# Per-batch gram products: two batches per matmul in two column halves, or one batch per matmul in four column quarters

**Profile.** One profiled execution on the slowest core, in us unless ns is written; L12 is line 12 of the kernel. 1 busy time (PEld: TensorE's weight loads), 2 busy tenths in 40 slices (PEclk: granted clock), 3 DMA queues, 4 the chain that ended last, 5 costly groups with the idle time before them and its releaser, 6 DMA issues.

```text
span 172.4 us, 5655 instructions
## 1 busy us (share of the span) xinstructions
PE 129.2 (75%) x2584; PEld 118.9 (69%) x2584; DVE 73.2 (42%) x178; ACT 69.9 (41%) x153; POOL 3.7 (2%) x10
## 2 busy tenths in 40 slices
PE   0589797777889796957589978766979977797660
PEld 0579696666878695947479967656968966696550
DVE  4046263526118553614323726262624735263440
ACT  2043544353414735333262455335352543544420
POOL 1000000000001000000000100000000100000001
PEclk9999999999699999999979999999999999999955
DMA  5999999999999999999999999999999993000004
GB/s 173 427 443 420 427 430 420 424 433 414 414 382 417 423 399 418 424 414 436 424 411 436 421 402 409 421 411 437 410 411 430 423 359 151 13 4 0 4 2 167
DMA packets 5543, 59.85 MB, mean 347 GB/s; under 512 B 592, under 2 KB 592, under 8 KB 1552
## 3 DMA queue, kind: packets, MB, share of 16 engines
q1 hardware_dynamic: 4752, 56.63, 79.0%
q0 software_dynamic: 768, 2.88, 4.4%
HBM read 28.31 MB, written 31.19 MB: 345 GB/s over the span
## 4 chain that ended last, share of the span: by engine, by line
PE 64%; issue 13%; ACT 13%; DVE 3%; DMA 3%; POOLq 0%; DVEq 0%
PE gram_ps L168 33%; PE tr_ps L154 24%; PE tr_ps L181 7%; ACT gram L220 5%; ACT xT L206 5%; DMA tile_x<-in_x_dram 3%; ACT gram L215 3%; DVE pairs L237 2%; DVE gram L220 1%; POOLq L42 0%; DVE gram L215 0%; DVE xT L206 0%; DVEq L42 0%; DVEq L230 0%; POOLq L79 0%
## 5 line engine op out<-in xcount | busy, mean ns | idle before, releaser
L168 PE MATMUL gram_ps<-xT 128*53 128x52 f32 x2048 | 58.9, 215 | 27.7 <-ACT xT L206 15.6
L168 PEld LDWEIGHTS gram_ps<-xT 128*53 128x53 f32 x2048 | 54.6, 130 | 34.3 <-ACT xT L206 19.3
L154 PE MATMUL tr_ps<-ident,tile_x 128*128 128x128 f32 x432 | 58.4, 291 | 7.6 <-DMA tile_x<-in_x_dram 6.5
L206 ACT COPY xT<-tr_ps 128x512 f32<-128x512 f32 x64 | 39.0, 633 | 47.9 <-PE tr_ps L154 46.5
L154 PEld LDWEIGHTS tr_ps<-ident,tile_x 128*128 128x128 f32 x432 | 50.8, 149 | 9.9 <-issue 8.3
L206 DVE COPY xT<-tr_ps 128x384 f32<-128x384 f32 x64 | 34.4, 557 | 45.3 <-PE tr_ps L154 43.5
L215 DVE COPY gram<-gram_ps 117x416 f32<-117x416 f32 x16 | 9.4, 590 | 31.0 <-PE gram_ps L168 31.0
L215 ACT COPY gram<-gram_ps 117x416 f32<-117x416 f32 x16 | 8.1, 505 | 31.1 <-PE gram_ps L168 31.1
L220 DVE COPY gram<-gram_ps 26x416 f32<-26x416 f32 x32 | 18.7, 584 | 0.8
L181 PE MATMUL tr_ps<-ident,gram 117*128 117x117 f32 x104 | 15.0, 300 | 2.5 <-issue 1.7
L220 ACT COPY gram<-gram_ps 26x416 f32<-26x416 f32 x32 | 15.9, 496 | 0.7
(11 more groups left out here) (1 smaller groups left out, 0.1 us busy)
## 6 DMA issues: line engine op xcount, KB each, us to landing
out_dram<-tile_x SPq DMA_DIRECT2D x16, 1728.0 KB, 46.4
tile_x<-in_x_dram SPq DMA_DIRECT2D x15, 1728.0 KB, 22.5
out_dram<-pairs POOLq DMA_DIRECT2D x4, 702.0 KB, 13.3
tile_x<-in_x_dram SPq DMA_DIRECT2D x1, 896.0 KB, 5.6
tile_x<-in_x_dram SPq DMA_DIRECT2D x1, 832.0 KB, 7.1
```

The costliest lines, as they stand in the source:

```text
L154: last = nc.tensor.transpose(tr_ps[fill % 2][:, half, f - f0, :], tile_x[t % slots][:, f, :], ident[:])
L168: last = nc.tensor.matmul(gram_ps[u][HALF_ROW * h:HALF_ROW * h + half_rows, q, 0:half_cols], two.rearrange("p b f -> p (b f)")[:, 1:HALF * ...
L206: copy(xT[t % 2][:, :, f0:f1], tr_ps[fill % 2][:, me, 0:f1 - f0, :].rearrange("p f b -> p b f")).then_inc(tr_copied[fill % 2], 1)
```

**Timings so far.**

| what | value |
|---|---|
| median of 3 runs | 173.17 us (171.8 to 174.04) |
| the profiled execution | 174.23 us, its span 172.4 us |
| mean granted TensorE clock | 0.955 |
| TensorE busy | 129.2 us (75%) |
| VectorE, ScalarE busy | 73.2 us, 69.9 us |
| gram matmuls (L168) | 2048 instructions, idle before them 27.7 us, of it 15.6 for ScalarE's xT copy and 11.3 "issue" |
| transposes of tiles (L154) | 432 instructions |
| transposes of the turns (L181) | 104 instructions; in the chain 13 take 1.75 us |
| data moved | 59.85 MB, mean 347 GB/s |

**Reference program.**

```python
# r_embeddings: (2048, 27, 128) float32
interactions = jnp.einsum('bfd,bgd->bfg', embeddings, embeddings)
flat_interactions = interactions[:, _TRIU_I, _TRIU_J]   # np.triu_indices(27, k=1)
flat_embeddings = embeddings.reshape(B, -1)
return jnp.concatenate([flat_embeddings, flat_interactions], axis=1)
```

**Patch.** Each product now takes one batch, with 26 columns of weights and 26 moving columns, in one of the four 32-column quarters of the array; a unit of 16 groups of four batches fills one PSUM bank, and there are four such slots instead of two. A unit is evicted with one copy. On TensorE and in the copies the two transpose units of the next tile stand ahead of the gram unit, and the turn of the first four tiles stands ahead of the first gram unit of tile 4 of the round. The 16 tiles are processed in two rounds of 8 in a hardware loop on TensorE, VectorE and ScalarE; tile slots are 8 instead of 11, and SyncE's order of loads and stores is changed to match. The flat part's stores, the transposes and the turn's transposes keep their shapes; the copies of the turn are addressed by the new row layout.

```diff
-HALF_ROW = 64
+ROW = 32
+ROUND = 8
-X_SLOTS = 11
...
-    used = HALF_ROW + half_rows
+    used = (GROUP - 1) * ROW + firsts
...
+            for s in range(turns):
+                for t in range(SUPER * s, SUPER * (s + 1)):
+                    store(t)
+                for t in range(SUPER * s, SUPER * (s + 1)):
+                    load_again(ROUND + t)
+            for t in range(ROUND, tiles):
                 store(t)
...
                 for q in range(gram_unit):
-                    b0 = (u * gram_unit + q) * GROUP
-                    for h in range(GROUP // HALF):
-                        two = xT[t % 2][:, b0 + HALF * h:b0 + HALF * (h + 1), :]
-                        last = nc.tensor.matmul(gram_ps[u][HALF_ROW * h:HALF_ROW * h + half_rows, q, 0:half_cols],
-                                                two.rearrange("p b f -> p (b f)")[:, 1:HALF * feats],
-                                                two[:, :, 0:firsts], start=True, stop=True)
+                    for n in range(GROUP):
+                        one = xT[m % 2][:, (u * gram_unit + q) * GROUP + n, :]
+                        last = nc.tensor.matmul(gram_ps[slot][ROW * n:ROW * n + firsts, q, 0:firsts],
+                                                one[:, 1:feats], one[:, 0:firsts], start=True, stop=True)
                 last.then_inc(gram_filled, 1)
...
-            for u in range(units):
-                transpose_unit(0, u)
-            for t in range(tiles):
-                for u in range(gram_units):
-                    gram_products(t, u)
-                    if u == 0 and t > 0 and t % SUPER == 0:
-                        turn(t // SUPER - 1)
-                    if t + 1 < tiles:
-                        for v in (2 * u, 2 * u + 1):
-                            transpose_unit(t + 1, v)
-            turn(supers - 1)
+            with pe.Fori(0, rounds) as i:
+                for u in range(units):
+                    transpose_unit(i, 0, u)
+                for m in range(ROUND):
+                    for u in range(gram_units):
+                        if m + 1 < ROUND:
+                            for v in (2 * u, 2 * u + 1):
+                                transpose_unit(i, m + 1, v)
+                        if m == SUPER and u == 0:
+                            turn(i, 0)
+                        gram_products(i, m, u)
+                turn(i, 1)
...
                 copy(gram[0:used, t0:t0 + gram_unit, :],
-                     gram_ps[u][0:used, :, firsts:half_cols]).then_inc(block_copied[me], 1)
-                eng.wait_ge(block_copied[me], t + 1)
-                for h in range(GROUP // HALF):
-                    p0 = HALF_ROW * h
-                    last = copy(gram[p0:p0 + firsts, t0:t0 + gram_unit, :],
-                                gram_ps[u][p0:p0 + firsts, :, 0:firsts])
-                last.then_inc(gram_copied[u], 1)
+                     gram_ps[slot][0:used, :, 0:firsts]).then_inc(gram_copied[slot], 1)
```

More of the change, by code:

```diff
@@ L10 @@
 GROUP = 4
-HALF = 2
-HALF_ROW = 64
+ROW = 32
 SUPER = 4
+ROUND = 8
 BANK = 512
-X_SLOTS = 11
 def build(nc, x, out):
     batches, feats, dim = x.shape
-    assert dim == P and HALF * feats <= HALF_ROW and batches % (P * SUPER) == 0
+    assert dim == P and feats <= ROW and GROUP * ROW == P and batches % (P * ROUND) == 0
     flat = feats * dim
@@ L23, in build @@
     firsts = feats - 1
-    half_cols = HALF * firsts
-    half_rows = HALF * feats - 1
-    used = HALF_ROW + half_rows
+    used = (GROUP - 1) * ROW + firsts
     tiles = batches // P
-    supers = tiles // SUPER
+    rounds = tiles // ROUND
+    turns = ROUND // SUPER
     groups = P // GROUP
@@ L31, in build @@
     gram_units = 2
+    gram_slots = 2 * gram_units
     gram_unit = groups // gram_units
-    assert gram_unit * HALF_ROW == 2 * BANK
-    slots = min(X_SLOTS, tiles)
-    late = tiles - slots
+    assert gram_unit * ROW == BANK and rounds == 2 and turns == 2
     tr_cut = [(feats * u + units - 1) // units for u in range(units + 1)]
@@ L49, in build @@
         ident = sb("ident", [P, P])
-        tile_x = [sb(f"tile_x{s}", [P, feats, dim]) for s in range(slots)]
+        tile_x = [sb(f"tile_x{s}", [P, feats, dim]) for s in range(ROUND)]
         xT = [sb(f"xT{s}", [P, P, feats]) for s in range(2)]
         gram = sb("gram", [used, SUPER * groups, firsts])
-        pairs = [sb(f"pairs{s}", [P, GROUP, n_pairs]) for s in range(2)]
+        pairs = [sb(f"pairs{s}", [P, GROUP, n_pairs]) for s in range(turns)]
         tr_ps = [ctx.enter_context(nc.psum_tensor(f"tr_ps{s}", [P, 2, BANK // P, P], F32)) for s in range(2)]
-        gram_ps = [ctx.enter_context(nc.psum_tensor(f"gram_ps{s}", [P, gram_unit, HALF_ROW], F32)) for s in range(2)]
+        gram_ps = [ctx.enter_context(nc.psum_tensor(f"gram_ps{s}", [P, gram_unit, ROW], F32))
+                   for s in range(gram_slots)]
         ident_zero = sem("ident_zero")
         consts_ready = sem("consts_ready")
[L60 to L63, removed]
+        first_half = sem("first_half")
+        x_loaded = [sem(f"x_loaded{s}") for s in range(ROUND)]
+        x_stored = [sem(f"x_stored{s}") for s in range(ROUND)]
         tr_filled = sem("tr_filled")
@@ L66, in build, with tr_fill, wait_fill_copied @@
         gram_filled = sem("gram_filled")
[L67 to L73, removed]
+        gram_copied = [sem(f"gram_copied{s}") for s in range(gram_slots)]
+        pairs_free = [sem(f"pairs_free{s}") for s in range(turns)]
+        pairs_stored = [sem(f"pairs_stored{s}") for s in range(turns)]
+        def tr_fill(m, u):
+            return units * (m + (1 if 4 * m + u >= 4 * (SUPER + 1) + 2 else 0)) + u
         def turn_fill(s, u):
-            return units * min(SUPER * s + SUPER + 1, tiles) + units * s + u
-        def wait_fill_copied(eng, fill):
-            eng.wait_ge(tr_copied[fill % 2], 2 * (fill // 2 + 1))
+            return units * (ROUND + 1) + u if s else units * (SUPER + 1) + 2 + u
+        def wait_fill_copied(eng, i, fill):
+            eng.wait_ge(tr_copied[fill % 2], fills * i + 2 * (fill // 2 + 2))
         def halves(u):
@@ L93, in load @@
             def load(t):
-                sp.dma_start(tile_x[t % slots][:], rows(x, t)).then_inc(x_loaded[t % slots], 16)
+                sp.dma_start(tile_x[t % ROUND][:], rows(x, t)).then_inc(x_loaded[t % ROUND], 16)
             def store(t):
                 if t == 0:
[L98 to L101, removed]
+                    sp.wait_ge(first_half, 16)
@@ L102, in store, with load_again @@
+                sp.wait_ge(x_loaded[t % ROUND], 16 * (t // ROUND + 1))
                 dst = rows(out, t)[:, 0:flat].rearrange("p (f d) -> p f d", f=feats)
-                sp.dma_start(dst, tile_x[t % slots][:]).then_inc(x_stored[t % slots], 16)
-            for h in range(2):
+                sp.dma_start(dst, tile_x[t % ROUND][:]).then_inc(x_stored[t % ROUND], 16)
+            def load_again(t):
+                sp.wait_ge(tr_filled, tr_fill(t - ROUND, units - 1) + 1)
+                sp.wait_ge(x_stored[t - ROUND], 16)
+                load(t)
@@ L106, in _ @@
+            for h, landed in enumerate((first_half, x_loaded[0])):
                 f0, f1 = half_cut[h], half_cut[h + 1]
-                sp.dma_start(tile_x[0][:, f0:f1, :], x[0:P, f0:f1, :]).then_inc(first_half[h], 16)
-            for t in range(1, slots):
+                sp.dma_start(tile_x[0][:, f0:f1, :], x[0:P, f0:f1, :]).then_inc(landed, 16)
+            for t in range(1, ROUND):
                 load(t)
-            for t in range(late):
-                store(t)
[L112 to L122, removed]
+            for s in range(turns):
[3 more added lines that the diff above has]
+                    load_again(ROUND + t)
@@ L124, in _ @@
+            for t in range(ROUND, tiles):
+                store(t)
+            for s in range(turns):
+                sp.wait_ge(pairs_stored[s], 16 * rounds)
+            for s in range(ROUND):
+                sp.wait_ge(x_stored[s], 16 * rounds)
         @block.gpsimd
         def _(pool):
+            for s in range(2):
+                pool.sem_inc(tr_copied[s], 2)
+            pool.sem_inc(gram_filled, 2 * gram_units)
+            for s in range(turns):
+                pool.sem_inc(pairs_free[s], 1)
@@ L129, in _ @@
                                     pattern=[[-1, P]], channel_multiplier=1).then_inc(consts_ready, 1)
[L130 to L134, removed]
+            for i in range(rounds):
+                for s in range(turns):
+                    if i > 0:
+                        pool.wait_ge(pairs_stored[s], 16 * i)
+                        pool.sem_inc(pairs_free[s], 1)
+                    for u in (units - 2, units - 1):
+                        wait_fill_copied(pool, i, turn_fill(s, u))
+                    dst = out[bass.ds((turns * i + s) * P * SUPER, P * SUPER)].rearrange("(t b) n -> t b n", b=GROUP)
```

(90 more changed lines are left out.)

8 lines of the change are left out of this document (4 added, 4 removed).

**Forecast.** TensorE, not the transfers, was taken to set the pace: 3.2 + 2.7 + 0.9 + 2.0 = 8.8 us a tile, 141 for 16, plus 12 ahead, 8 behind and 4 for the seam: 165 us, range 148 to 205.

**Effect.** The kernel now needs 29.6% more time.

The changed kernel takes 224.91 us (median; 223.06 to 225.77) against 173.6 us for the kernel before, measured beside it: a ratio of 1.296, with a 95% interval of 1.283 to 1.310. It is slower by some 51 us. The kernel before took 170.2 to 174.2 us from execution to execution, so each experiment is given with its ratio to it where there is one.

What follows compares the result with a forecast made beforehand.

Steps and rivals of the forecast that it cites:

- the cost of an instruction packet: TensorE's instruction fetches: about 40 packets instead of 20, about 0.9 us exposed for each, taken as 2.0 us a tile.
- the sum: TensorE's time a tile: 3.2 transposes, 2.7 gram, 0.9 turn, 2.0 packets, 8.8 us; 165 us with ends and seam.
- The price of fully exposed fetches: Case where each TensorE instruction fetch is fully exposed at 2 us: about 190 us in all; no chance of its own.
- The gram passes: Gram on TensorE: 256 instructions a tile over four side-by-side quarters, 8 to 13 ns each, 2.1 to 3.3 us a tile.
- The strongest way to the other side: Rival for gram: 27 ns floor per instruction in any quarter, 6.9 us a tile, about 230 us; no chance of its own.
- The order: Transposes issued ahead of gram, with one copy instead of three, remove copy waits of about 2.7 us between gram runs.
- The seam: Between the two rounds of the loop: some 4 us added once.
- the ends: Time outside the tiles: 12 us ahead of the first gram and 8 us behind the last.

**Why the prediction was wrong.**

**The main cause.** The kernel got slower because the small products double TensorE's instructions for gram (from 2048 to 4096 matmuls, each with its weight load), and TensorE could not be fed with them. Its idle time without a visible cause rose from 14.0 to 75.2 us, in gaps in the middle of gram runs, mostly 254 to 256 instructions apart. From nearly every one of them it resumed 2.2 to 2.9 us after the start of a 16 KB packet of the instruction queue. With half of the products left out, everything else as changed, the packets fell from 38 to 22 and the time from 224.9 to 161.7 us, while gram's busy time fell by only 12.0 us; the idle time without a visible cause fell by 43.0. With the small products and the one copy alone put into the kernel before it took 220.5 us, against 172.4. The wait for a fetch is not recorded itself; it is read from the packets and from what the count of instructions does. The Trainium skill ("Runtime: NRT & Kernel Launch", section "Instruction fetch mechanics") says that an engine's sequencer streams instructions in 16 KiB blocks of 256, fetching the next while it executes the current one, and that crossing a block is mostly hidden. The block size agrees with this trace (0.62 MB in 38 packets); "mostly hidden" does not, at 75.2 us of 221.2 (6.0 of them at the seam of the loop).

**The step that failed: the cost of an instruction packet.** The prediction saw the gaps, named instruction fetches as their cause, foresaw about 40 packets, and priced each at 0.9 us exposed, 2.0 us a tile. Measured were 75.2 us for 38 packets, 2.0 us each or 4.7 us a tile: 43 us more than the sum held. The price of 0.9 us is worked out nowhere (the trace before has 14.0 us of such idle time for 20 packets, 0.7 each), and 40 packets at 0.9 are 2.25 us a tile, not 2.0. The error is of kind, not only of size: what a packet exposes is no constant. It is the time from packet to packet less the work that its 250 instructions hold. In the changed kernel, while the transfers ran at about 420 GB/s, TensorE resumed with a new packet every 6.1 to 6.8 us from 47 to 67 us; with the transfers over it was every 3.5 to 3.9 us. The packet took about 1 us in both; with full data queues it mostly started 3.6 to 4.4 us after TensorE had resumed from the last gap, with empty ones mostly 1.0 to 1.4 us after it. What holds it back in between is not recorded. The kernel before took longer than 6.8 us on average to use one up, waits included (20 packets in 172.4 us), so little showed; after the change one holds 2.8 to 3.9 us of work in that stretch, and 2.2 to 3.5 us show. The prediction took an average from a kernel with slack and carried it to one without.

**The price of fully exposed fetches was too low by its own terms.** It gave 190 us for 2 us a packet. The sum holds 32 us for packets (2.0 us a tile); 40 packets at 2 us are 80, so 48 us on top of 165, or 213 us, outside the range to 205. Put in correctly, that case would have weighed against a gain.

**The gram passes: right, and worth little here.** It was said that the four quarters run side by side at 8 to 13 ns a pass, 2.7 us a tile. At the full clock 128 passes took 1.20 us, 9.4 ns each, so 2.4 us a tile against 3.5 with the wide products (27 ns each, half as many); at half the clock 121 took 1.57 us, 13.0 ns each. Gram's busy time fell from 58.9 to 49.1 us. The strongest way to the other side, a floor of 27 ns for every instruction and about 230 us, did not happen; that its time lies near the measured 224.9 us is chance, the kernel was slower for another reason. The Trainium skill ("TensorEngine Tiling (Array Packing)", section "Instruction Overhead") states some 60 cycles of overhead for each matmul, and the same latency for 1 column as for 60. As the spacing of passes that go to different quarters this does not hold here: 9.4 ns are 23 cycles at 2.4 GHz.

**The order: right.** It was said that the copies would leave the chain. With the order alone changed the kernel took 154.9 us against 172.4 (ratio 0.904), the 15.6 us that gram waited for ScalarE's xT copy gone. The change joined a gain of 17 us with a loss of 48 (the products and the one copy alone: 220.5 us). Together they took 224.9 us, not less than the products alone, and 218.5 us without the loop, 2 us less than them. An explanation that fits: once instruction packets set the pace, the waits that the order removes were no longer what ended last. In the kernel with the products alone the wait for ScalarE's xT copy had already shrunk to 8.4 us, with 62.6 us of issue beside it on the gram and tile-transpose lines.

**The seam.** 4 us were reckoned for it. Written out without the loop the kernel took 218.5 us, some 6 less; the ratios to the kernel before, 1.296 and 1.275, give under 4. Either way the term was about right.

**The clock.** In the first round TensorE's granted clock read 0.5 to 0.8 in many slices, means of its levels of 1.2 and 2.4 GHz. It fell in or soon after gaps of 2.2 to 6.7 us, though not with each of them; from 151 to 202 us, where no gap was longer than 1.8 us, it stayed at 1.00. 14 transposes took 3.15 us at a granted clock of 0.50 and 1.68 us at 1.00. The transposes' busy time rose from 58.4 to 68.0 us. The prediction had no term for it. Where the packets set the pace, slower work would mostly fill the gap it lies beside, so it looks like a consequence of the gaps more than a cause of its own; this is argued, and how much it adds was not isolated. TensorE's busy time came to 131.0 us in all, where the sum had 109 (6.8 us for each of 16 tiles) and a part of the ends.

**What to carry to other kernels.**

Count an engine's instructions as you count bytes: here TensorE got some 250 of them every 6 to 7 us beside full data queues and every 3.5 to 4 us beside empty ones, so a stretch whose 250 instructions hold less work than that is bound by the supply. Splitting a matmul into smaller ones for parts of the array can pay only as long as the work of such a packet stays above that time. When a trace shows short "issue" gaps in the middle of a run that waits for nothing, look whether instruction packets fall there, and test a change's parts one by one: here the order alone was 10% faster.

**What the runs showed that was not expected.**

- Gram passes slow down less than the clock: 128 of 26 columns took 1.20 us at a granted clock of 1.00 and 1.70 us at 0.50, where transposes took nearly twice as long. Why was not tried.
- The pace of the instruction packets depends on the data queues, though the packets take about 1% of the transfer engines' time: 8 packets in 30 us with the data over, 4 in 30 us at 425 GB/s. In the first round, with most of the stores left out, 11 instead of 9 in 53 us. The packet's own transfer is no slower beside the data, about 1 us either way: it starts later.
